# Graph attention with residual and layer norm: another order of the last projections on TensorE and of three VectorE operations in the last group

**Trace summary.** How to read it: one execution, slowest core, us unless ns; L and a number is a source line. 1 busy time by engine, 2 the same in 40 slices (tenths; PEclk the granted TensorE clock), 3 DMA queues, 4 the chain that set the end, 5 groups by cost and what they waited for, 6 DMA issues and landing times.

```text
span 623.9 us, 19025 instructions
## 1 busy us (share of the span) xinstructions
PE 605.3 (97%) x5856; PEld 532.4 (85%) x5856; DVE 561.4 (90%) x2562; ACT 469.7 (75%) x1869; POOL 372.3 (60%) x392
## 2 busy tenths in 40 slices
PE   6978999999999999999999999999999999999995
PEld 4867989889898897989889898897989889898894
DVE  5887899989999999899999999999899999999986
ACT  3848688777877878688777877878688777877891
POOL 2567474675737566574675837566574675837751
PEclk9979999999999999999999999999999999999998
DMA  8210031220313103031220313103031220313102
GB/s 288 76 47 23 3 119 54 87 83 0 118 50 118 50 5 129 34 118 50 86 82 0 118 50 118 50 8 130 30 118 50 93 75 0 118 50 102 52 2 101
DMA packets 30694, 44.97 MB, mean 72 GB/s; under 512 B 1232, under 2 KB 28368, under 8 KB 30672
## 3 DMA queue, kind: packets, MB, share of 16 engines
q1 hardware_dynamic: 30672, 44.70, 20.7%
HBM read 32.11 MB, written 12.58 MB: 72 GB/s over the span
## 4 chain that ended last, share of the span: by engine, by line
PE 91%; DVE 3%; ACT 1%; DMA 1%; SPq 1%; issue 1%; POOLq 0%; POOL 0%; DVEq 0%
PE ps_proj L644 30%; PE ps_proj L664 16%; PE ps_proj L654 16%; PE ps_scores L689 13%; PE ps_scores L680 8%; PE ps_oT L701 8%; DMA wo_raw<-in_woT 1%; DVE neg_logits L415 1%; ACT probs L310 1%; DVE probs_T L467 1%; DVE abs_max L423 0%; SPq L181 0%; DVE v L454 0%; SPq L192 0%; SPq L186 0%
## 5 line engine op out<-in xcount | busy, mean ns | idle before, releaser
L310 ACT ACTIVATE probs<-neg_logits,neg_max 128x128 f32<-128x128 f32 x768 | 300.1, 403 | 105.9 <-DVE neg_max L415 105.9
L258 POOL TENSOR_TENSOR probs<-probs,row_scale 128x512 f32<-128x512 f32 x192 | 204.1, 1066 | 227.0 <-DVE row_scale L436 226.4
L415 DVE CUSTOM_DVE_ANT_0 neg_logits<-ps_scores,neg_adj 128x128 f32<-128x128 f32 x768 | 165.7, 285 | 4.2 <-PE ps_scores L680 3.9
L310 ACT ACTIVATION_READ_ACCUMULATOR probs<-neg_logits,neg_max 128x1 f32 x768 | 153.6, 200 | 0.0
L423 DVE TENSOR_REDUCE abs_max<-neg_logits 128x4 f32<-128x512 f32 x192 | 125.9, 676 | 0.0
L326 ACT COPY probs_T<-ps_scores 128x512 f32<-128x512 f32 x184 | 94.3, 601 | 15.5 <-PE ps_scores L689 15.4
L689 PE MATMUL ps_scores<-ident,probs 128*128 128x128 f32 x768 | 91.6, 272 | 0.0
L689 PEld LDWEIGHTS ps_scores<-ident,probs 128*128 128x128 f32 x768 | 86.6, 141 | 3.5 <-DVE neg_max L415 0.2
L664 PE MATMUL ps_proj<-wo_hi,oT_hi 128*128 128x384 f32 x189 | 65.9, 349 | 0.0
L664 PE MATMUL ps_proj<-wo_hi,oT_lo 128*128 128x384 f32 x189 | 64.0, 338 | 0.0
L664 PE MATMUL ps_proj<-wo_lo,oT_hi 128*128 128x384 f32 x189 | 63.9, 338 | 0.0
(11 more groups left out here) (70 smaller groups left out, 1048.0 us busy)
## 6 DMA issues: line engine op xcount, KB each, us to landing
xT_raw<-in_xT SPq DMA_DIRECT2D x15, 768.0 KB, 5.6
x_rows<-in_x SPq DMA_DIRECT2D x15, 768.0 KB, 4.5
out<-y SPq DMA_DIRECT2D x15, 768.0 KB, 3.6
adj_raw<-in_adj SPq DMA_DIRECT2D x16, 256.0 KB, 3.7
xT_raw<-in_xT SPq DMA_DIRECT2D x3, 256.0 KB, 4.4
x_last<-in_x SPq DMA_DIRECT2D x1, 768.0 KB, 6.0
out<-y_last SPq DMA_DIRECT2D x4, 192.0 KB, 2.0
wv_raw<-in_wvT SPq DMA_DIRECT2D x1, 576.0 KB, 7.3
```

Of the source, the lines that this page charges most:

```text
L258: nc.gpsimd.tensor_tensor(e, e, row_scale[:, u % E_RING].unsqueeze(2).to_broadcast([P, HC, N]), ALU.mult).then_inc(probs_scaled, 1)
L310: last = nc.scalar.activation(probs[:, r, h], neg_logits[:, u % A_RING, h], ACT.Exp, scale=-1.0, bias=neg_max[:, r, h:h + 1], accum_out=ex ...
L415: last = nc.vector.tensor_tensor_reduce(out=neg_logits[:, u % A_RING, h], in0=ps_scores[h][:, b * N:(b + 1) * N], in1=neg_adj[:, b], scale ...
```

**Starting point.**

- time, median of 3 runs: 625.04 us (624.89 to 626.09)
- the profiled execution: 625.7 us, its span 623.9 us
- busy: PE, PEld, DVE, ACT, POOL: 97%, 85%, 90%, 75%, 60%
- granted TensorE clock, mean: 0.991 of full
- share of PE in the chain that ended last: 91%
- stretch 611.4 to 615.4: busy PE, DVE, ACT, POOL: 4.00, 2.87, 0.59, 0.25 us
- stretch 615.4 to 624.0: busy PE, DVE, ACT, POOL: 0.91, 5.75, 0.00, 1.55 us

**Task.**

```
x: (64, 128, 384) float32, adj: (64, 128, 128), 12 heads of 32
q = x @ Wq.T;  k = x @ Wk.T;  v = x @ Wv.T + bv
a = q k^T * 384**-0.5 + adj            # per graph and head
a = softmax(a);  rows of which all logits are 0 give 0
o = (a @ v) @ Wo.T + bo
y = x + o
out = (y - mean(y)) / sqrt(var(y) + 1e-5)
```

**Change tried.** In the last group's third step VectorE takes the statistics of graph 0 of the group ahead between the row scales of the last two units, and no longer after `low_oT(g, 1)`. In `end`, two of the four normalisations of the group ahead, with the wait for `inv_std`, stand before `low_oT(g, 2)` and two behind it. TensorE projects graph 3 of the last group in one piece, nine matmuls, after the last chunk of graphs 0 to 2; before, its chunks 0 and 1 (six matmuls) came ahead of these, and its chunk 2 behind.

```diff
@@ last_third_step @@
                 scale_of_rows(g, UNITS - 2)
+                statistics(g - 1, 0, y)
                 scale_of_rows(g, UNITS - 1)
                 residual(g - 1, 3, ps_proj[OUT_BANK[3]])
@@ end @@
                 low_oT(g, 1)
-                for b in range(GB):
+                for b in range(1, GB):
                     statistics(g - 1, b, y)
                 for b in range(GB):
                     mean_and_variance(g - 1, b)
                 var_plus_eps(g - 1, 0, GB, var_eps_done)
+                dve.wait_ge(inv_std_done, at(g - 1, 1, 0))
+                for b in (0, 1):
+                    normalise(b, y)
                 low_oT(g, 2)
-                dve.wait_ge(inv_std_done, at(g - 1, 1, 0))
-                for b in range(GB):
+                for b in (2, 3):
                     normalise(b, y)
                 last_layer_norms(g)
@@ tensor, body @@
                     last_out(last, 1, range(3))
-                    project_out(last, 3, ps_scores[0], (0, 1))
                     last_out(last, 2, range(3))
-                    project_out(last, 3, ps_scores[0], (2,))
+                    project_out(last, 3, ps_scores[0])
                     return
```

**After the run.** About level: a run takes 0.2% less time than it did.

| | before | with the change |
|---|---|---|
| time, median of 20 runs each, side by side | 625.49 us (624.69 to 626.90) | 624.34 us (623.02 to 625.95) |
| ratio | | 0.998, 95% interval 0.9972 to 0.9987 |
| profiled execution: span | 623.9 us | 623.2 us |

The kernel is a little faster: 0.2% down, the interval reaching from 0.13% to 0.28%. The difference of the two medians is 1.15 us; the two spans differ by 0.7 us only. The traces show where both numbers come from.

The account below looks back on a forecast made before the run. TensorE was taken to bound the end first and VectorE after it. Moving six matmuls behind graphs 0 to 2 takes off 1.04 us: 625.04 - 1.04 = 624.0 us, range 623.5 to 624.9.

Parts of the forecast that it names:

- The main cause: End of TensorE: six matmuls of graph 3 put behind graphs 0 to 2 complete the banks of graphs 0 and 1 1.04 us earlier.
- That TensorE's end would not move, and graph 3 would not wait: End: TensorE still stops at about 616.3 us; graph 3's residual moves from 617.66 to 616.6 us without waiting.
- That VectorE's order was needed: End of VectorE: four normalisations fill 612.72 to 614.36 us; with two done before the low part, it is free at about 613.55.
- That the early normalisations would end just before the low part's input: Before the last chunk's low part: two normalisations end at about 612.0 us, just before its input at 612.11 us.
- a slack of 0.38 us: Before the last chunk on TensorE: its low part ends at 612.80 us, before the chunk's start at 613.18 us.
- The strongest way that the prediction named to the slower side: End: GpSimd's late power holds the low part, TensorE stops, and a late row scale adds to it: 626.4 us.

**Why the prediction was right.**

The forecast was 624.0 us: a gain of 1.04 us, or 0.17%, from the 625.04 us of three runs. The median with the change was 624.34 us, and the ratio to the kernel before, run side by side, was 0.998 with an interval from 0.9972 to 0.9987, in which the 0.17% lies. The kernel before took 625.49 us in that comparison (20 runs); the same gain taken from there gives 624.45 us. Whole times scatter by more than the gain, so the steps below are judged in the traces. There, times are counted from the start of the last values matmuls, at 610.41 us before and at 610.69 us with the change, and the stretch from there to the end of the span is called the tail. It took 13.49 us and takes 12.51 us. A bank is the buffer in which TensorE gathers the output of one graph.

**The main cause.** The last chain of VectorE work starts when the banks of graphs 0 and 1 are complete and VectorE is free, whichever is later. Six matmuls of graph 3, 1.04 us long, had stood ahead of those banks. Behind them they cost nothing, since graph 3's residual is the last of the four: in the changed kernel its bank was complete at 616.64 us (its last matmul started at 616.30 us and took 0.34 us), and VectorE came to it at 616.91 us. Counted from the last values matmuls, graph 0's residual came 1.03 us earlier, and the last normalisation 1.02 us earlier. With three of the six matmuls put back ahead, 0.50 us of it was lost again.

**That TensorE's end would not move, and graph 3 would not wait.** This held but for 0.05 us. Graph 3's last matmul started 5.61 us after the last values matmuls began, against 5.56 us before, and its residual ran straight behind graph 2's with no idle time.

**That VectorE's order was needed.** The prediction saw that four normalisations of the group ahead would keep VectorE busy past the early bank, and that two of them had to move. With only TensorE's order changed, the last normalisation came 0.57 us earlier and not 1.02 us, with these four in the chain of waits. With only VectorE's order changed it came 0.06 us later: VectorE waited 1.26 us for the bank in place of 0.42 us. Both conditions have to be met for one start, so the two parts are worth 0.57 and about 0 us alone and 1.02 us together.

**That the early normalisations would end just before the low part's input.** The last chunk needs its low part from VectorE, and that needs ScalarE's rounding. The prediction had the two early normalisations end 0.11 us before this rounding (612.0 against 612.11 us). They ended 0.02 us behind it, at 612.37 against 612.35 us: a tie, and the low part started 1.69 us after the last values matmuls began, against 1.70 us before. The moved statistics made this possible: it went into 0.68 us of idle time, of which 0.21 us was left. With all four statistics kept behind the low part of the chunk before, and the rest of the change made, the last low part started 0.40 us after its input was ready, TensorE lost about 0.3 us in the starts of two matmuls, and the last normalisation came 0.28 us later than with the whole change. The Trainium skill's page "TensorE: Matmul & The Clock Gate", section "Architectural detail: the array is 16× 32×32, not 1× 128×128", says that VectorE's queue is strictly first in, first out. The trace of that kernel agrees: the low part, ready to go, stood 0.40 us behind the two normalisations.

**What was loose in it.** The prediction let the low part end at 612.80 us and the last chunk begin at 613.18 us, a slack of 0.38 us. The slack was about 0.05 us. The 613.18 us is where the chain's piece begins and not where TensorE starts on it: in the kernel before, the first of the six matmuls started at 613.02 us, and its weight load at 612.85 us. TensorE loads one operand of each matmul as its weights, here the chunk's, and the wait for the low part holds this load: with the statistics not moved the weight loads stood idle for 0.35 us until the low part was there. In the changed kernel the low part ended at 613.07 us, the load started at 613.13 us and the matmul at 613.30 us. So the margin was 0.06 us; that it was enough is luck as far as the prediction goes. The wait also stands one matmul earlier than the data needs, as the first matmul of a chunk takes the rounded part and only the second takes the low part; a later wait was not tried. The Trainium skill's page "TensorE: Matmul & The Clock Gate", section "Step-by-step: what each phase is for", says that TensorE pulls weight loads ahead of matmuls in flight. This trace agrees: the load at 613.13 us started 0.17 us ahead of its matmul, while the matmul of 613.12 us (0.34 us long) was running.

**What could have made it slower.** The strongest way that the prediction named to the slower side, a late power on GpSimd that holds the low part, did not come: the power started 0.08 us after the variances and took 1.02 us, as before. No run came near its price of 1.4 us (626.4 us). With the statistics not moved, and so the power later, the cost was 0.28 us, far from turning the sign.

**Spans and times.** The spans of the two profiled executions differ by 0.7 us, the tails by 0.98 us. The 0.28 us between them came in the opening, ahead of all that was changed: the output weights landed 0.29 us later, the mean granted clock from 20 to 60 us was 0.91 in both, and from 82 us to the tail both took 528.56 us.

**What to carry to other kernels.**

When the last stage of a kernel passes from one engine to another, order the feeding engine's last work by what the other takes first, and leave to the end what it takes last; the gain is at most the length of the work moved, and only as far as the receiving engine is free by then. Look for the receiving engine's leftover work and for idle time to put it in: here TensorE's order alone gave half of the gain, and VectorE's order alone none. Read the moment at which an operand has to be ready from the start of the weight load that waits for it, and not from the start of a piece in the chain of waits: here that was the difference between a slack of 0.38 us and one of about 0.05 us. A change that acts on the last 13 us of 625 is best measured from an event in the trace just ahead of it, since whole times scatter by more than it is worth.

**What the runs showed that was not expected.**

- The openings of one and the same code differ by more than the change is worth. The last values matmuls began at 609.51 to 610.69 us in the traces of the six kernels (before, with the change, and the four with parts of it), and all of that spread was there at 82 us: from one load of `x_rows` at 81 to 82 us on it took 528.54 to 528.57 us in each of them. TensorE's mean granted clock from 20 to 40 us was 0.89 to 0.94, and the output weights were in use from 15.78 to 16.77 us on. Which of the two makes how much of the spread was not tried.
- A VectorE instruction starts 0.08 us before the recorded end of the one ahead when nothing holds it (614.49 against 614.57 us with only TensorE's order changed). A stretch of VectorE work is shorter than the sum of its recorded durations, which made the gain of that kernel 0.52 us and not 0.44 us.
- The matmuls of the last projections followed one another every 0.176 us with the change and every 0.174 us before (17 steps from 613.30 to 616.30 us and from 613.02 to 615.97 us), which makes the 0.05 us by which TensorE ends later. Why was not tried; the kernel with the statistics not moved has 0.174 us too.
